# Four biases of a decoder layer moved from TensorE to ScalarE, VectorE and POOL

**Trace summary.** One profiled execution on the slowest core, in us unless ns is written; L12 is line 12 of the kernel. 1 busy time (PEld: TensorE's weight loads), 2 busy tenths in 40 slices (PEclk: granted clock), 3 DMA queues, 4 the chain that ended last, 5 costly groups with the idle time before them and its releaser, 6 DMA issues.

```text
span 1654.4 us, 27958 instructions
## 1 busy us (share of the span) xinstructions
PE 1532.2 (93%) x11366; PEld 1110.5 (67%) x11366; DVE 1438.5 (87%) x1775; ACT 854.0 (52%) x924; POOL 209.9 (13%) x154
## 2 busy tenths in 40 slices
PE   7588999999999999999999999999999999979655
PEld 6364767778686767677686867677686867645443
DVE  5799898989989898989899898989899898978755
ACT  1316465655737364555647363656647363645422
POOL 1343102020201102020201002020201001000000
PEclk9789999999999999999999999999999999988877
DMA  6342405031140504041130404050221405040000
GB/s 223 133 50 109 61 14 74 2 65 23 30 58 18 71 14 74 2 74 15 44 45 24 65 14 74 7 80 4 52 37 30 58 15 75 1 71 2 14 0 13
DMA packets 100132, 75.88 MB, mean 46 GB/s; under 512 B 6044, under 2 KB 85148, under 8 KB 99496
## 3 DMA queue, kind: packets, MB, share of 16 engines
q1 hardware_dynamic: 100008, 74.10, 24.6%
HBM read 52.58 MB, written 20.97 MB: 44 GB/s over the span
## 4 chain that ended last, share of the span: by engine, by line
PE 79%; DVE 9%; ACT 4%; issue 4%; DMA 2%; SPq 1%; POOL 1%; POOLq 0%; DVEq 0%; ACTq 0%
PE psum L826 17%; PE psum L957 14%; PE psum L976 7%; PE psum L867 7%; PE psum L888 7%; PE psum L846 6%; PE psum L994 6%; PE psum L901 5%; PE psum L930 2%; ACT attn_mem L1028 2%; PE psum L912 1%; DVE ffn_mem L1414 1%; DMA ffn_mem<-in_L_ffn_w_gate 1%; PE psum L986 1%; PE psum L824 1%
## 5 line engine op out<-in xcount | busy, mean ns | idle before, releaser
L1307 DVE TENSOR_REDUCE mneg<-psum 128x4 f32<-128x1024 f32 x256 | 302.0, 1218 | 23.8 <-PE psum L867 21.4
L1028 ACT ACTIVATE attn_mem<-psum 128x1024 f32<-128x1024 f32 x256 | 254.0, 1035 | 71.9 <-PE psum L901 69.5
L1025 ACT ACTIVATE ffn_mem<-psum 128x1024 f32<-128x1024 f32 (+1 forms) x112 | 104.6, 936 | 240.4 <-PE psum L922 131.4
L901 PE MATMUL psum<-attn_mem,kst 98*128 98x512 bf16 x512 | 143.5, 382 | 13.8 <-ACT attn_mem L1028 7.5
L867 PE MATMUL psum<-kst,attn_mem 96*128 96x256 bf16 x1024 | 144.1, 278 | 11.4 <-DVE mneg L1307 3.4
L1414 DVE TENSOR_TENSOR ffn_mem<-ffn_mem 128x1024 f32<-128x1024 f32 x128 | 150.3, 1213 | 0.6
L888 PE MATMUL psum<-attn_mem,vpad 128*32 128x256 f32 x2048 | 138.8, 389 | 1.8 <-ACT attn_mem L1028 0.6
L976 PE MATMUL psum<-had,ffn_mem 128*128 128x128 f32 x1024 | 123.6, 280 | 17.6 <-DVE ffn_mem L1414 17.4
L976 PEld LDWEIGHTS psum<-had,ffn_mem 128*128 128x128 f32 x1024 | 120.5, 195 | 26.1 <-issue 24.0
L994 PE MATMUL psum<-downT,qdT 128*128 128x512 fp8e4 x512 | 123.4, 397 | 12.6 <-ACT qdT L1025 12.6
L1455 POOL TENSOR_TENSOR rstd<-vare,neg_half 128x2 f32<-128x2 f32 x16 | 23.9, 1493 | 866.1 <-DVE vare L1201 866.0
(11 more groups left out here) (149 smaller groups left out, 2659.2 us busy)
## 6 DMA issues: line engine op xcount, KB each, us to landing
attn_mem<-q_dram SPq DMA_DIRECT2D x192, 128.0 KB, 7.1
q_dram<-work SPq DMA_DIRECT2D x48, 256.0 KB, 2.3
x_in<-in_x SPq DMA_DIRECT2D x16, 512.0 KB, 3.8
out<-r SPq DMA_DIRECT2D x32, 256.0 KB, 7.3
ffn_mem<-in_L_ffn_w_gate SPq DMA_DIRECT2D x1, 4096.0 KB, 22.0
ffn_mem<-in_L_ffn_w_up SPq DMA_DIRECT2D x1, 4096.0 KB, 13.8
ffn_mem<-in_L_ffn_w_down SPq DMA_DIRECT2D x1, 4096.0 KB, 12.5
c_in<-in_ctx SPq DMA_DIRECT2D x16, 128.0 KB, 2.1
```

The costliest lines, as they stand in the source:

```text
L901: last = mm(region(v, n)[:, h * L:(h + 2) * L], kst[0:KM, g, t * P:(t + 1) * P], qst[0:KM, GQ * g + h:GQ * g + h + 2, :], start=True, stop ...
L1025: return nc.scalar.activation(dst, src, ACT.Copy)
L1028: return nc.scalar.activation(dst, src, ACT.Exp, **kw)
L1307: nc.vector.tensor_reduce(mneg[:, h, t, GQ * g:GQ * (g + 1)], region(f"max{u}", n).rearrange("p (h t) -> p h t", h=GQ), AX_X, ALU.max, neg ...
```

**Timings so far.**

- median of 3 (lowest, highest): 1653.69 us (1653.35, 1653.77)
- the profiled execution: its time, its span: 1656.21 us, 1654.4 us
- granted TensorE clock, mean: 0.959
- busy PE: 1532.2 us, 93%
- busy DVE (VectorE): 1438.5 us, 87%
- busy ACT (ScalarE): 854.0 us, 52%
- busy POOL (GpSimd): 209.9 us, 13%
- chain that ended last: PE 79%, DVE 9%, ACT 4%, issue 4%

**Reference program.**

```python
q = x @ Wq.T + bq;  k = x @ Wk.T + bk;  v = x @ Wv.T + bv
phi_q, phi_k = elu(q) + 1, elu(k) + 1
context = phi_q * cumsum(phi_k * v, axis=1) * 32 ** -0.5
x = layernorm(x + context @ Wo.T + bo)
x = layernorm(x + cross_attention(x, ctx, ctx))        # 32 query heads, 8 key/value heads of 16
h = act_quant(fwht(x))                                 # Hadamard, 8 bits per token
gate, up = h @ ternary(w_gate).T, h @ ternary(w_up).T  # 2048 each
x = layernorm(x + act_quant(fwht(silu(gate) * up)) @ ternary(w_down).T)
```

**Modification.**

- K, V, Q, O: the bias matmul ahead of each accumulation is gone (12 of 256 columns and 2 of 512 per batch).
- K and Q: before, ScalarE made exp(z - 1) of a biased z + 1 in PSUM in one pass of 1024, and VectorE took max(min(exp, 1), z + 1). Now ScalarE makes relu(-z - b) in four passes of 256, one per chunk of features with its own per-partition bias, then exp(-that) in one pass of 1024 in SBUF; VectorE adds b + 1 and takes the maximum in four passes of 256.
- V: VectorE adds the bias and multiplies by phi_k in four passes of 256, in place of one of 1024.
- O: POOL adds the bias row, replicated on all partitions, to the input rows once they have been transposed; VectorE's addition of these rows to O waits for that.
- The start: three biases are loaded as columns (elements of 4 bytes), one as a replicated row, under a semaphore of their own; 13 small VectorE steps that built the rows and the selector become two.
- The lists of all engines are ordered anew, with the same steps but for the new one of POOL. In the repeating part the order within a batch differs in many places, as do the PSUM banks.

```diff
@@ TensorE
-                    mm(o, brow[:, e * P:(e + 1) * P], bsel[:, j, :], start=True, stop=False)
                     for c in range(DC):
-                        last = mm(o, wT[w][:, c, e * P:(e + 1) * P], xT[:, c, :], start=False, stop=c == DC - 1)
+                        last = mm(o, wT[w][:, c, e * P:(e + 1) * P], xT[:, c, :], start=c == 0, stop=c == DC - 1)
...
-                    mm(o, bsel[:, 3, 0:P], brow[:, :], start=True, stop=False)
                     for c in range(DC):
-                        last = mm(o, phiq[:, c, t * P:(t + 1) * P], wT["o"][:, c, :], start=False, stop=c == DC - 1)
+                        last = mm(o, phiq[:, c, t * P:(t + 1) * P], wT["o"][:, c, :], start=c == 0, stop=c == DC - 1)
@@ ScalarE
+                def exp_below_zero(self, n, u, j, k):
+                    unit_filled(act, u, n)
+                    act.wait_ge(bias_set, BIASES)
+                    for c in range(DC):
+                        nc.scalar.activation(work[:, 1, c * L:(c + 1) * L], region(u, n)[:, c * L:(c + 1) * L], ACT.Relu,
+                                             bias=nbcol[:, j, c:c + 1], scale=-1.0).then_inc(relu_made.sem, 1)
+                    after(act, relu_made, n, DC * (k + 1))
+                    exp(work[:, 1, :], work[:, 1, :], scale=-1.0).then_inc(elu_made.sem, 1)
...
-                    unit_filled(act, "K", n)
-                    exp(work[:, 1, :], region("K", n), bias=neg_one[:, 0:1]).then_inc(elu_made.sem, 1)
+                    self.exp_below_zero(n, "K", 0, 0)
@@ VectorE
-                    nc.vector.scalar_tensor_tensor(out=work[:, 2, :], in0=work[:, 1, :], scalar=1.0, in1=region("K", n),
-                                                   op0=ALU.min, op1=ALU.max).then_inc(phik_made.sem, 1)
+                    dve.wait_ge(bias_set, BIASES)
+                    for c in range(DC):
+                        nc.vector.scalar_tensor_tensor(out=work[:, 2, c * L:(c + 1) * L], in0=region("K", n)[:, c * L:(c + 1) * L],
+                                                       scalar=bcol1[:, 0, c:c + 1], in1=work[:, 1, c * L:(c + 1) * L],
+                                                       op0=ALU.add, op1=ALU.max).then_inc(phik_made.sem, 1)
...
-                    nc.vector.tensor_tensor(work[:, 2, :], region("V", n), work[:, 2, :], ALU.mult)\
-                        .then_inc(kv_made.sem, 1)
+                    for c in range(DC):
+                        nc.vector.scalar_tensor_tensor(out=work[:, 2, c * L:(c + 1) * L], in0=region("V", n)[:, c * L:(c + 1) * L],
+                                                       scalar=bcol[:, 1, c:c + 1], in1=work[:, 2, c * L:(c + 1) * L],
+                                                       op0=ALU.add, op1=ALU.mult).then_inc(kv_made.sem, 1)
@@ VectorE, x_o
                     unit_filled(dve, "O", n)
+                    after(dve, xb_made, n)
@@ POOL
+                def x_bias(self, n):
+                    if n == 0:
+                        pool.wait_ge(biases_in, 16 * 4)
+                    after(pool, x_loaded, n)
+                    after(pool, xT_made, n)
+                    nc.gpsimd.tensor_tensor(x_in[:, :, :], x_in[:, :, :],
+                                            brow[:, :].rearrange("p (o d) -> p o d", o=1).broadcast_to([P, LT, D]),
+                                            ALU.add).then_inc(xb_made.sem, 1)
@@ SyncE, start
-                    for j, b in enumerate((bk, bv, bq, bo)):
-                        sp.dma_start(braw[3 * j:3 * j + 3], b.rearrange("(o d) -> o d", o=1).broadcast_to([3, D]))\
-                            .then_inc(consts_in, 16)
+                    for j, b in enumerate((bk, bv, bq)):
+                        sp.dma_start(bcol[:, j, :], b.rearrange("(c p) -> p c", p=P),
+                                     allow_slow_non_contiguous=True).then_inc(biases_in, 16)
+                    sp.dma_start(brow[:, :], bo.rearrange("(o d) -> o d", o=1).broadcast_to([P, D])).then_inc(biases_in, 16)
```

More of the change, by code:

```diff
@@ L51, in decoder_layer @@
     HALF = F // 2
-    CONSTS = 10
-    BIASES = 5
-    NB = 4
+    CONSTS = 9
+    BIASES = 2
     assert (L, T, D, F, DK) == (256, 256, 512, 2048, 128)
@@ L78, in decoder_layer @@
         wT = {m: sb(f"wT_{m}", [P, DC, D]) for m in "qkvo"}
-        brow = sb("brow", [P, D], BF16)
-        bsel = sb("bsel", [P, NB, L], BF16)
+        bcol = sb("bcol", [P, 3, DC])
+        bcol1 = sb("bcol1", [P, 3, DC])
+        nbcol = sb("nbcol", [P, 3, DC])
+        brow = sb("brow", [P, D])
         keep = sb("keep", [P, DC, L], BF16)
-        neg_one = sb("neg_one", [P, 1])
-        bmask = sb("bmask", [12, 2, NB])
         gateT = sb("gateT", [P, DC, F], FP8)
@@ L102, in decoder_layer @@
         qres = work[:, 2, :].rearrange("p (c l) -> p c l", c=DC)
-        braw, bres = (work[0:12, 0, D * i:D * (i + 1)] for i in range(2))
-        bpart = [work[0:12, 1, 256 * i:256 * (i + 1)].bitcast(BF16) for i in range(3)]
         OT = sb("OT", [P, NG, L])
@@ new lines, in decoder_layer @@
+            "act": """x_load@0 x_k.1@0 x_q.3@0 x_kst.0@0 x_kst.1@0 t_quarter.0.0@0 t_quarter.0.1@0 x_load@1 t_quarter.0.2@0 x_split@0
+                t_quarter.0.3@0 x_q1@0 x_k.1@1 x_q.3@1 s_mT.0@0 s_scores.0@0 s_scores.1@0 s_scores.2@0 s_scores.3@0 s_pv.0@0
+                s_scores.4@0 t_quarter.1.0@0 s_pv.1@0 t_quarter.1.1@0 s_scores.5@0 s_scores.6@0 s_scores.7@0 x_kst.0@1
+                t_quarter.1.2@0 s_pv.2@0 t_quarter.1.3@0 s_pv.3@0 s_mT.1@0 s_scores.8@0 s_scores.9@0 s_scores.10@0 s_scores.11@0
+                s_scores.12@0 s_pv.4@0 s_scores.13@0 s_pv.5@0 s_scores.14@0 s_scores.15@0 s_pv.6@0 x_kst.1@1 s_pv.7@0 x_load@2
+                x_split@1 x_q1@1 t_quarter.2.0@0 x_k.1@2 t_quarter.2.1@0 t_quarter.2.2@0 t_quarter.2.3@0 x_q.3@2 d_hT@0 d_hx@0
+                d_round@0 d_row@0 s_mT.0@1 d_qx@0 c_gate.0@0 s_scores.0@1 c_gate.1@0 c_gate.2@0 c_gate.3@0 s_scores.1@1
+                s_scores.2@1 s_pv.0@1 s_scores.3@1 s_scores.4@1 s_scores.5@1 s_pv.1@1 s_scores.6@1 s_pv.2@1 s_scores.7@1
+                x_kst.0@2 s_mT.1@1 s_pv.3@1 c_H.0.0@0 c_H.0.1@0 s_scores.8@1 s_scores.9@1 s_scores.10@1 s_scores.11@1
+                s_scores.12@1 s_pv.4@1 s_scores.13@1 s_pv.5@1 s_scores.14@1 s_scores.15@1 x_kst.1@2 x_split@2 c_round.0@0
+                s_pv.6@1 s_pv.7@1 x_q1@2 x_load@3 c_q.0@0 c_H.1.0@0 c_H.1.1@0 c_round.1@0 c_q.1@0 x_k.1@3 d_hT@1 d_hx@1
+                d_round@1 d_qx@1 s_mT.0@2 d_row@1 x_q.3@3 c_gate.0@1 s_scores.0@2 c_gate.1@1 c_gate.2@1 c_gate.3@1 s_scores.1@2
+                s_scores.2@2 s_pv.0@2 s_scores.3@2 s_scores.4@2 s_scores.5@2 s_pv.1@2 s_scores.6@2 s_pv.2@2 s_scores.7@2
+                x_kst.0@3 s_mT.1@2 s_pv.3@2 c_H.0.0@1 c_H.0.1@1 s_scores.8@2 s_scores.9@2 s_scores.10@2 s_scores.11@2
+                s_scores.12@2 s_pv.4@2 s_scores.13@2 s_pv.5@2 s_scores.14@2 s_scores.15@2 x_kst.1@3 x_split@3 c_round.0@1
+                s_pv.6@2 s_pv.7@2 x_q1@3 x_load@4 c_q.0@1 c_H.1.0@1 c_H.1.1@1 c_round.1@1 c_q.1@1 x_k.1@4 d_hT@2 d_hx@2
+                d_round@2 s_mT.0@3 d_qx@2 d_row@2 x_q.3@4 s_scores.0@3 c_gate.0@2 c_gate.1@2 c_gate.2@2 c_gate.3@2 s_scores.1@3
+                s_scores.2@3 s_pv.0@3 s_scores.3@3 s_scores.4@3 s_scores.5@3 s_pv.1@3 s_scores.6@3 s_pv.2@3 s_scores.7@3
+                x_kst.0@4 s_mT.1@3 s_pv.3@3 c_H.0.0@2 c_H.0.1@2 s_scores.8@3 s_scores.9@3 s_scores.10@3 s_scores.11@3
+                s_scores.12@3 s_pv.4@3 s_scores.13@3 s_pv.5@3 s_scores.14@3 s_scores.15@3 x_kst.1@4 x_split@4 c_round.0@2
+                s_pv.6@3 s_pv.7@3 x_q1@4 x_load@5 c_q.0@2 c_H.1.0@2 c_H.1.1@2 c_round.1@2 c_q.1@2 x_k.1@5 d_hT@3 d_hx@3
+                d_round@3 d_qx@3 s_mT.0@4 d_row@3 x_q.3@5 c_gate.0@3 s_scores.0@4 c_gate.1@3 c_gate.2@3 c_gate.3@3 s_scores.1@4
+                s_scores.2@4 s_pv.0@4 s_scores.3@4 s_scores.4@4 s_scores.5@4 s_pv.1@4 s_scores.6@4 s_pv.2@4 s_scores.7@4
+                x_kst.0@5 s_mT.1@4 s_pv.3@4 c_H.0.0@3 c_H.0.1@3 s_scores.8@4 s_scores.9@4 s_scores.10@4 s_scores.11@4
+                s_scores.12@4 s_pv.4@4 s_scores.13@4 s_pv.5@4 s_scores.14@4 s_scores.15@4 x_kst.1@5 x_split@5 c_round.0@3
+                s_pv.6@4 s_pv.7@4 x_q1@5 x_load@6 c_q.0@3 c_H.1.0@3 c_H.1.1@3 c_round.1@3 c_q.1@3 x_k.1@6 d_hT@4 d_hx@4
+                d_round@4 d_qx@4 s_mT.0@5 d_row@4 x_q.3@6 c_gate.0@4 s_scores.0@5 c_gate.1@4 c_gate.2@4 c_gate.3@4 s_scores.1@5
+                s_scores.2@5 s_pv.0@5 s_scores.3@5 s_scores.4@5 s_scores.5@5 s_pv.1@5 s_scores.6@5 s_pv.2@5 s_scores.7@5
+                x_kst.0@6 s_mT.1@5 s_pv.3@5 c_H.0.0@4 c_H.0.1@4 s_scores.8@5 s_scores.9@5 s_scores.10@5 s_scores.11@5
+                s_scores.12@5 s_pv.4@5 s_scores.13@5 s_pv.5@5 s_scores.14@5 s_scores.15@5 x_kst.1@6 x_split@6 c_round.0@4
+                s_pv.6@5 s_pv.7@5 x_q1@6 x_load@7 c_q.0@4 c_H.1.0@4 c_H.1.1@4 c_round.1@4 c_q.1@4 x_k.1@7 d_hT@5 d_hx@5
+                d_round@5 d_qx@5 s_mT.0@6 d_row@5 x_q.3@7 c_gate.0@5 s_scores.0@6 c_gate.1@5 c_gate.2@5 c_gate.3@5 s_scores.1@6
```

(119 more changed lines are left out.)

628 lines of the change are left out of this document (262 added, 366 removed).

**Effect.** The kernel now needs 0.83% more time.

The changed kernel takes 1669.67 us, median of 5 (1666.08 to 1670.43), against 1653.35 us (1652.87 to 1653.77): ratio 1.0083, 95% interval 1.0072 to 1.0094. It is slower by 14 us by the ratio, 16 us by the two medians.

What follows compares the result with a forecast made beforehand. The prediction took TensorE to bound the kernel away from its two ends. From 1653.7 us it took 28 for the bias matmuls, added 6 for waits on VectorE and took off 2 for the start: near 1630 us, range 1610 to 1656.

Steps and rivals of the forecast that it cites:

- What the removal gives: On TensorE, twelve bias matmuls of 256 columns and two of 512 leave each batch: 1.76 us per batch, 28 us over 16.
- its window of 90 us: From 690 to 780 us, about one batch: PE busy 89.25 of 90 us, VectorE 81.86, ScalarE 51.59.
- slot: Time on TensorE from a bias matmul's start to the next matmul's: 0.11 us for 256 columns, estimated 0.22 for 512.
- The price of the additions: Per batch about 2 us more on VectorE, 3.1 on ScalarE, 3 on POOL; 4 to 8 us given back for waits on VectorE.
- The strongest way to the other side: VectorE's 8.1 us of idle per period can't be squeezed, so its 2 us add to each: about 1686 us; slower had 0.15.
- The reordered lists: In the tail, 103 us of PE in 155 us, the reordered schedule was to cost or gain a few us.
- The start: At the kernel's start, preparing the bias rows leaves VectorE's way: a gain of 1 to 4 us.

**Why the prediction was wrong.**

1. **What the removal gives was too large.** The forecast took TensorE for the only bound, since it was busy 99% of the repeating part, and counted each bias matmul's slot in full, 28 us in all. It also took its window of 90 us for the period, which is 92.24 us. The slots are as read (1.76 us per batch, from one matmul's start to the next), but with the 14 matmuls per batch removed and nothing added, the kernel took 1638.3 us against 1653.8, a ratio of 0.9909, or 15 us, and the period fell from 92.24 to 91.08 us, by 1.16 us and not 1.76. Of the other 0.6 us, 0.17 went into longer slots of the matmuls of K, V and Q and 0.31 into two short steps, the transposes of the score maxima and a product with ones; PE's listed idle time rose by 0.13 us only. So a busy share of 99% hid time in which the matmul stream was not at its own pace. What holds these slots was not isolated.

2. **The price of the additions was the step that failed.** The forecast expected about 2 us more of VectorE and 3.1 us more of ScalarE per batch and let them cost 4 to 8 us in all, because neither engine was full. The durations were nearly right: VectorE's three split passes added 1.3 us per batch (four chunks of 256 take 1.66 us, one pass of 1024 1.22 us), less than forecast; ScalarE's relu passes about 3 us. What they cost was not: with the lists of before the change's work took 1693.6 us, 54 us more than the same lists without bias matmuls and additions; with the new lists it was 19.5 us more, still over twice the most that was forecast. The load alone does not explain this: ScalarE was busy only 56% of the period, and leaving its relu passes out of the changed kernel still gave back 9 us. The waits show a longer path. K and Q pass ScalarE, then VectorE, and their PSUM banks are then filled by the next stage's matmuls; every list runs strictly in order. With the relu passes ahead of it, Q's exp was late for VectorE by 1.65 us in each batch (24.8 us over 15 waits, against 2.6 us in the kernel before), and the matmuls that take over Q's banks waited on VectorE in turn. There POOL's added pass also moved POOL's other work onto VectorE's: one pass of VectorE took 1003 ns in the mean instead of 700. For VectorE's own added 1.3 us, no run separates load from path.

3. **The strongest way to the other side had the sign.** It held that VectorE's idle time is latency that can't be squeezed, and gave 1686 us. With the lists unchanged the measured time was 1693.6 us, but that it came so near is luck: the rival added 32 us of VectorE and took nothing off for the removal, and the runs show -15 and +54 us. Its mechanism holds in part: in the new lists the additions made VectorE 1.3 us busier per batch, its idle time shrank by only 0.45 us (7.97 to 7.52), and the period grew by 0.85 us. And it was named too narrowly. In the changed kernel, leaving out ScalarE's relu passes gave back 0.56% (9 us), and full-width passes on VectorE 0.67% (11 us); the two overlap, as in the repeating part they gave back 0.65 and 0.70 us of 0.85 us. It deserved more than 0.15.

4. **The reordered lists were not in the sum.** The forecast put them at a few us in the tail, either way. The new lists with the old work cost 0.77%, 12.7 us: the period is 93.41 us instead of 92.24, and the first batches are slower, while the time after the last batch's scan is 9 us shorter. For the new work they are the better ones by 25 us. With them VectorE is busy 85.23 us per batch, with the lists of before 86.54 us, and its wait of 1.65 us for Q's exp is gone; the rest of the 25 us was not traced. Thus the change can be read in two ways that give the same end: with the lists of before, -15 us for the matmuls, +54 for the additions, -25 for the lists; with the new ones, +12.7 for the lists, -18.5 for the matmuls, +19.5 for the additions. Either way the sum is +14 us.

5. **The start.** One to four us were to be gained, since VectorE no longer builds the bias rows (16 small instructions became two). The changed kernel does reach VectorE's first scan (the running sum, one per batch) at 44.65 us, before 46.03 us, but that is the lists' doing: the new lists with the old work reach it at 39.91 us. The new work loses 4.7 us there. The timeline of PE in the changed kernel shows what holds it (start us, duration us, and the idle time before with its cause):

```profile
7.26 3.65 PE L763 MATMUL psum<-ident,attn_mem 128*128 128x128 f32 x16 [7.26 <-DVE ident L1161]
14.46 1.75 PE L763 MATMUL psum<-ident,attn_mem 128*128 128x128 f32 x7 [3.56 <-DMA attn_mem<-in_L_attn_Wk]
```

The kernel before ran these transposes through from 7.79 us. Three biases are loaded as columns, in elements of 4 bytes, and one as a row replicated on all partitions, just ahead of the second weight matrix. This is issued at 5.64 us and not 3.63, and lands 8.8 us after its issue and not 6.0, so 4.8 us later in all. In the first 40 us there are 1744 packets under 512 B, against 156 before. The Trainium skill, page "DMA: Bandwidth & Descriptors", section "Why small descriptors are slow (HBM only)", says that each packet and each descriptor costs a fixed amount whatever it carries. The trace agrees in direction, with its 1588 more small packets and the later landing; the columns were not tried apart from the replicated row.

The main cause of the measured outcome: the work that replaces the bias matmuls costs as much as they did. In the changed kernel's own lists the split passes on ScalarE and VectorE, POOL's pass and the bias loads cost 19.5 us (ratio 0.9965 to 1.0083), against the 18.5 us that the bias matmuls had cost (1.0077 to 0.9965). What is left is the lists: by themselves, with the old work, they are 12.7 us worse than the old ones, and the new work needs them, as it is 25 us slower without them. Shown by runs are these three sums, and that leaving out the relu passes gives back 9 us and full-width passes on VectorE 11 us. Not shown are how the 19.5 us divide, since these two overlap and 4.8 us of it is already there at the first scan, and which of the lists' many moves cost the 12.7 us.

**What to carry to other kernels.**

A bias matmul of 0.11 us on the bound engine is cheap: four of them, 0.44 us, give the four chunks of K their own biases, which one full-width pass with one per-partition scalar can't. Their replacement took 0.45 us more on VectorE and 1.5 us more on ScalarE. Before work moves to engines with idle time, ask what waits for the result and whose buffer it holds, and price it as delay in the list of each engine after it, not as load. And when a change comes with a new schedule, run each half alone: here the new work alone was 39 us slower than the kernel before and the new lists alone 12.7 us, while both together are 14 us slower, so neither the whole nor one half tells what the other does. And when two pieces are left out one at a time, look whether what they give back can be added: here either alone gave back most of the same 0.85 us per batch.

**What the runs showed of the hardware.**

- VectorE's 256-wide pass on PSUM with a per-partition scalar is listed with 0.475 us, but four in a row take 1.66 us, 0.415 us each; as one pass of 1024 it takes 1.28 us. The Trainium skill, page "VectorE: DVE Perf Modes", section "The TRN2 errata — SBUF-src ops pay a fixed extra latency per instruction", says that the latency of SBUF shows between instructions, so that a large tile pays it once and small ones each time. The trace agrees in direction, with 0.38 us for three more instructions, here with one operand in SBUF and one in PSUM.
- ScalarE's four relu passes of 256 take 1.56 us, against 1.02 us for one exp of 1024 from PSUM without a bias and 1.11 us with one.
- POOL's addition of a replicated row to 1024 f32 per partition takes 2.36 us, less than the 3 us estimated from a half as wide pass:

```profile
L1489 POOL TENSOR_TENSOR x_in<-x_in,brow 128x1024 f32<-128x1024 f32 x16 | 37.7, 2355 | 15.3 <-ACT work L1023 15.3
```
- Passes of VectorE and POOL that run at the same time can take longer. With the new work in the old lists, VectorE's addition of 512 f32 (SBUF to SBUF) beside POOL's passes took 1.37 us instead of 0.69, and POOL's copy of 768 took 3.09 us instead of 2.13 (start us, duration us):

```profile
1028.22 2.37 POOL L1480 TENSOR_TENSOR x_in<-x_in,brow 128x1024 f32<-128x1024 f32 x1 [4.80 <-ACT work L1014]
1030.55 3.09 POOL L1433 TENSOR_SCALAR kst_in<-c_in 128x768 bf16<-128x768 f32 x1
...
1029.77 1.37 DVE L1307 TENSOR_TENSOR r<-att,y 128x512 f32<-128x512 f32 x1
```
